# Row maxima 17 tiles ahead in a four-layer graph-attention kernel

**Trace summary.** The page is one execution under the profiler, slowest core; times in us unless marked ns, Lnnn a source line. Parts: engine busy times, 40 slices in busy tenths (PEclk is TensorE's granted clock), DMA queues, the critical chain, the costliest instruction groups (busy, mean ns, idle before and its releaser), DMA issues.

```text
span 3527.1 us, 86381 instructions
## 1 busy us (share of the span) xinstructions
PE 3265.5 (93%) x36768; PEld 1451.4 (41%) x36768; DVE 3075.5 (87%) x4892; ACT 2973.4 (84%) x2954; POOL 403.9 (11%) x414
## 2 busy tenths in 40 slices
PE   3899999999999998999999998889999999998998
PEld 2333333333333333444444343333444444444776
DVE  6989898898986899989988996998898889868887
ACT  1898778788787888999989998888999999887776
POOL 2001011010010421000000003410000000000233
PEclk8899999999999999999999999999999999999999
DMA  9998787787872121222222222212222222222773
GB/s 146 133 206 126 115 123 115 118 121 116 125 109 97 49 73 61 85 85 82 76 74 84 85 73 73 73 61 85 74 84 75 83 85 73 85 85 102 259 261 96
DMA packets 155715, 364.37 MB, mean 103 GB/s; under 512 B 48832, under 2 KB 118464, under 8 KB 122560
## 3 DMA queue, kind: packets, MB, share of 16 engines
q1 hardware_dynamic: 83616, 287.53, 23.1%
q0 software_dynamic: 67584, 67.12, 20.9%
q10 hardware_dynamic: 4128, 4.19, 0.6%
HBM read 490.80 MB, written 69.34 MB: 159 GB/s over the span
## 4 chain that ended last, share of the span: by engine, by line
PE 42%; DVE 19%; issue 19%; ACT 11%; DMA 7%; POOL 2%; SPq 0%; DVEq 0%; ACTq 0%; POOLq 0%
PE banks L1264 16%; PE banks L1251 10%; DVE scrap L820 9%; ACT prob L659 8%; PE banks L1272 5%; DMA row_scratch<-row_cols 5%; PE banks L1356 5%; DVE banks L906 4%; PE banks L1239 3%; ACT banks L648 3%; DMA rows<-row_scratch 2%; POOL e_small L553 1%; DVE part_max L820 1%; DVE adj_f L1063 0%; PE banks L1147 0%
## 5 line engine op out<-in xcount | busy, mean ns | idle before, releaser
L820 DVE CUSTOM_DVE_ANT_0 scrap<-t_row,ring 128x1024 int8<-128x1024 f32 x1536 | 1823.3, 1225 | 17.5 <-issue 7.5
L1264 PE MATMUL banks<-prob,h_mem 128*64 128x512 f32 x6144 | 1630.9, 611 | 43.7 <-ACT prob L659 24.0
L659 ACT ACTIVATE prob<-banks,at_col 128x1024 f32<-128x1024 f32 x944 | 1047.8, 1111 | 170.4 <-PE banks L1251 162.9
L648 ACT ACTIVATE banks<-rows,tb_col 128x1024 f32<-128x1024 f32 x944 | 1053.8, 1116 | 68.1 <-DMA rows<-row_scratch 57.6
L906 DVE SCALAR_TENSOR_TENSOR banks<-rows,nb_col 128x1024 f32<-128x1024 f32 x592 | 762.6, 1292 | 332.5 <-ACT prob L659 326.9
L1251 PEld LDWEIGHTS banks<-big_diag,ring 128*64 128x64 fp8e4 x24576 | 768.8, 110 | 686.0 <-issue 437.0
L1251 PE MATMUL banks<-big_diag,ring 128*64 128x128 bf16 x24576 | 980.8, 223 | 59.0 <-DVE banks L906 58.0
L659 ACT ACTIVATE prob<-banks,t_col 128x1024 f32<-128x1024 f32 x592 | 655.8, 1108 | 79.8 <-PE banks L1251 77.7
L1239 PEld LDWEIGHTS banks<-rows_sb,sel 3*128 3x128 bf16 x1888 | 89.2, 91 | 843.6 <-ACT banks L648 518.6
L1239 PE MATMUL banks<-rows_sb,sel 3*128 3x512 bf16 x1888 | 371.8, 390 | 63.8 <-ACT banks L648 62.6
L1264 PEld LDWEIGHTS banks<-prob,h_mem 128*64 128x64 f32 x6144 | 308.4, 137 | 161.4 <-ACT prob L659 109.2
(11 more groups left out here) (176 smaller groups left out, 909.3 us busy)
## 6 DMA issues: line engine op xcount, KB each, us to landing
ring<-mask_bytes SPq DMA_DIRECT2D x192, 1024.0 KB, 4.8
ring<-in_adj POOLq DMA_DIRECT2D x128, 512.0 KB, 12.5
mask_bytes<-ring SPq DMA_DIRECT2D x64, 1024.0 KB, 4.8
rows<-row_scratch SPq DMA_DIRECT2D x32, 512.0 KB, 5.7
out_x<-x_cur SPq DMA_DIRECT2D x8, 256.0 KB, 3.7
row_scratch<-row_cols SPq DMA_DIRECT2D x16, 8.0 KB
prob<-in_L_gnn_a SPq DMA_DIRECT2D x6, 0.2 KB, 7.1
prob<-in_L_gnn_W SPq DMA_DIRECT2D x3, 16.0 KB, 7.0
```

Of the source, the lines that this page charges most:

```text
L648: act.activation(z(k), rows[:, S % 2, 0, :], ACT.Relu, bias=tb_col[:, lp, jb:jb + 1]).then_inc(relu_score, 1)
L659: act.activation(prob[:, k % PROBS, :], z(k), ACT.Exp, bias=shift[:, lp, jb:jb + 1]).then_inc(exp_done, 1)
L820: dve.tensor_tensor_reduce(scrap[:, no % 2, :], t_row[:, W * c:W * c + W], chunk(g)[:, b, :], 1.0, -3.0e38, ALU.subtract, ALU.max, part_ma ...
L1264: last = pe.matmul(banks[F * h:F * h + F, 6, :], x_aug[:, jb, :], prob[:, k % PROBS, BANK * h:BANK * h + BANK], start=fresh, stop=False, s ...
```

**Starting point.**

| | before |
|---|---|
| median of 3 runs | 3541.24 us |
| profiled execution, its own time | 3528.94 us |
| its span | 3527.1 us |
| TensorE matmul busy | 3265.5 us (93%) |
| VectorE busy | 3075.5 us (87%) |
| ScalarE busy | 2973.4 us (84%) |
| row maxima (L820), VectorE | 1823.3 us in 1536 |
| chain of work that ended last | TensorE 42%, VectorE 19%, issue 19%, ScalarE 11%, DMA 7% |

**Computes.**

```python
def attention_layer(h, adj, W, a):        # layers 2, 3 (slopes 0.2, 0.01); layer 1 is much alike
    Wh = h @ W
    e = leaky_relu((Wh @ a1)[:, None] + (Wh @ a2)[None, :])
    attention = softmax(where(adj > 0, e, -9e15), axis=1)
    return elu(attention @ Wh)
# after each layer: x = layernorm(x + layer(x)); layer 4: relu(adj.T @ x @ U.T / degree)
```

**Modification.**

`AHEAD`, the number of a stripe's maxima that are taken one stripe earlier still, goes from 13 to 17, so in layers 2 and 3 a stripe's maxima end at tile 46 instead of 50. In stripe 7 of layers 1 and 2 the 56 + 17 maxima are dealt evenly over tiles 6 to 63; before, 56 stood in tiles 6 to 54 and 13 in tiles 55 to 63. The fills of `t_row` start every six tiles instead of seven. In stripe 0 of layers 2 and 3, 39 maxima of the next stripe stand in tiles 0 to 37, then the last eight of this stripe and of the next in tiles 38 to 50, and 17 of the stripe after from tile 47; before, 59 were dealt evenly over tiles 0 to 50, and 13 from tile 51.

```diff
-AHEAD = 13
-EARLY_CHUNKS = 57
+AHEAD = 17
+LAST_CHUNK_FROM = 38
+FIRST_DONE = 51
...
-    LAST_FIRST = 54
...
     def trow_at(u):
-        c = u // (SB - 1)
+        c = u // 6
         at = {0: 0, 2: 1, 4 if c == 0 else 3: 2}
-        return (c, at[u % (SB - 1)]) if c < NS - 1 and u % (SB - 1) in at else None
+        return (c, at[u % 6]) if c < NS - 1 and u % 6 in at else None
...
         if s == NS - 1:
             if L == LAYERS - 1:
                 return []
-            if u > LAST_FIRST:
-                return [(S + 2, n) for n in range(AHEAD) if LAST_FIRST + 1 + n * (TS - LAST_FIRST - 1) // AHEAD == u]
-            return [(S + 1, n) for n in range(SPLIT) if 6 + n * 7 // 8 == u]
+            jobs = [(S + 1, n) for n in range(SPLIT)] + [(S + 2, n) for n in range(AHEAD)]
+            return [job for i, job in enumerate(jobs) if 6 + i * (TS - 6) // len(jobs) == u]
...
-        if u >= TS - AHEAD:
-            return [(S + 2, u - TS + AHEAD)] if s < NS - 2 else []
+        next_stripe = [(S + 2, u - TS + AHEAD)] if u >= TS - AHEAD and s < NS - 2 else []
         if s > 0:
-            return [(S + 1, u + AHEAD)]
-        first = [(S + 1, n) for n in range(AHEAD, EARLY_CHUNKS)] + [(S, n) for n in range(SPLIT, TS)]
-        jobs = first + [(S + 1, n) for n in range(EARLY_CHUNKS, TS)]
-        return [job for i, job in enumerate(jobs) if i * (TS - AHEAD) // len(jobs) == u]
+            return next_stripe if u >= TS - AHEAD else [(S + 1, u + AHEAD)]
+        soon = [(S + 1, n) for n in range(AHEAD, SPLIT)]
+        late = [(S, n) for n in range(SPLIT, TS)] + [(S + 1, n) for n in range(SPLIT, TS)]
+        jobs = [job for i, job in enumerate(soon) if i * LAST_CHUNK_FROM // len(soon) == u]
+        jobs += [job for i, job in enumerate(late)
+                 if LAST_CHUNK_FROM + i * (FIRST_DONE - LAST_CHUNK_FROM) // len(late) == u]
+        return jobs + next_stripe
```

**After the run.** Run time stayed within half a per cent, up by 0.47%.

The changed kernel takes 3556.79 us (median of 6 runs, 3552.67 to 3559.82) against 3540.5 us (6 runs) of the kernel before: ratio 1.0047, 95% interval 1.0034 to 1.0060. It is slower by about 16 us.

A forecast was written before the change was run, and what follows sets the result against it. Tile time was taken as shared closely by TensorE, ScalarE and VectorE, plus row waits at stripe starts. Terms summed to +3 to +5 us, less what earlier fills may give back: 3543 us, range 3530 to 3556.

The forecast's parts named there:

- the earlier row columns bring nothing in inner stripes: Inner stripes, layers 2 and 3: columns done at 1631.57, store issued at 1637.60; earlier maxima leave the 52.0 us wait.
- inner stripes as zero: Inner stripes of layers 2 and 3 keep one maximum a tile, so they were counted as zero.
- each stripe 0 about +1 us: Stripe 0, layers 2 and 3: about -5 us in the first 38 tiles, +6 in tiles 38 to 50, perhaps +1.
- nothing is gained at the end of stripe 6: End of stripe 6: four maxima, about 1.3 us each, leave where VectorE is busy 15.21 of 34 us; no gain.
- the term for stripe 7: Stripe 7: four maxima enter where VectorE is busy 47.62 of 48 us; +3 us in layer 2, nothing in layer 1.
- which has more room: Layer 1's stripe 7: said to have more room than layer 2's, so nothing was counted for it.
- Even dealing there uses a little slack: Stripe 7: dealing the maxima evenly was to use a little slack; +3 us was counted for layer 2's.
- The forecast's strongest rival: Stripes 0 shorten by 5 us; late maxima and stripes 7's earlier row columns fall into waits: about 3530 us; faster had 0.28.

The follow-up runs named there:

- Another kernel with a lead of 13: The kernel before with 62 instead of 56 of stripe 7's 69 maxima in tiles 6 to 54, row fills every six tiles: 3529.53 us, ratio 1.0014.

**Why the prediction was wrong.**

The forecast was 3543 us, within 0.2% of before the likeliest, in a range of 3530 to 3556. The kernel took 3556.79 us, 16 more than before.

**The main cause.** The lead of 17 takes four row maxima out of stripe 6 of layers 2 and 3, where VectorE had time to spare, and puts four more into stripe 7 of layers 1 and 2, where it is nearly full (47.62 of 48 us in the middle). With the lead of 17 and the old dealing up to tile 54 the kernel took 12.7 us more than before (3536.24 against 3523.57 us on the chip of the experiments), and VectorE's busy time in layer 2's stripe 7 and the next stripe 0 rose from 247.46 to 252.65 us while its idle time stayed (31.9 and 32.6). With the lead alone put back to 13 the changed kernel took 3525.08 us there, 1.5 more than before, where the whole change costs 16 us; this run has fewer maxima ahead of tile 55 too (58 instead of 62), so it is the other one that parts the two causes.

**The second part** is even dealing. With the 69 maxima of before, but 62 instead of 56 of them ahead of tile 55, the kernel took 6.0 us more. The row store waits for the mask of tile 55, which came 7.1 us later in layer 2's stripe 7, and with seven maxima left behind it VectorE ran dry for 6.3 of the 10 us in which the rows arrived (none of them before). The two parts overlap: 12.7 and 6.0 make 18.7, and the change as a whole 16.

**Where the forecast held.**
- It said that the earlier row columns bring nothing in inner stripes, because the store waits for the mask of tile 55. The slack grew from 6.0 to 12.3 us and the row waits from 57.6 to 67.2 us in the profiled executions. With the store issued behind the load that waits for tile 47 instead, the waits for rows vanished from the page and the kernel took 63 us less than before.
- It counted inner stripes as zero: with leads of 13 and 17 on one chip, twelve of them took 1442.0 and 1443.3 us. Another kernel with a lead of 13 took 1433.9 for them, so this holds to some 8 us.
- It gave each stripe 0 about +1 us, -5 in the first 38 tiles and +6 in tiles 38 to 50. They took 1.1 and 1.2 us more: 4.2 and 6.3 us less between the masks of tiles 7 and 39, and 5.7 more from there to tile 55 in both. The window from which it read that VectorE is full in tiles 38 to 50 lies at tiles 46 to 55, though; four of the five maxima went to tiles 47 to 50, so the size came out all the same.
- It said that nothing is gained at the end of stripe 6: VectorE's busy time fell from 15.21 to 10.90 us of 34, and TensorE did 373 matmuls in both.

**The step that failed** is the sizing of the term for stripe 7: +3 us in layer 2 and nothing in layer 1, "which has more room". Four maxima into a full VectorE was the right mechanism; the traces show +9.0 us in layer 2's stripe 7 and +3.2 us in layer 1's, and with the four maxima alone the loss was 12.7 us. Three things were missed:
- "Even dealing there uses a little slack" counted on slack that took up nothing. Four maxima at 1.3 us are 5.2 us; layer 2's stripe 7 and the next stripe 0 show 4.8 us more VectorE work, and its idle time there grew too, from 31.9 to 37.3 us.
- The forecast knew that the store waits for tile 55 and used it for the inner stripes alone. In stripe 7 the change puts six more maxima ahead of that tile, which by themselves cost 6.0 us; the forecast has no term for it.
- Layer 1's stripe 7 has spare time in its middle, but in the 28 us around its end (from 1248) VectorE was busy for 26.57. Read as an average, the room was there; where the next stripe waits, it was not. With the lead of 17 and the old dealing, all 17 behind tile 54, layer 2's stripe 0 took 7.9 us more, 5.8 of them lost by the mask of its tile 7.

The forecast's strongest rival, about 3530 us, counted on earlier row columns of stripes 7, and they did come earlier: before, SyncE waited 4.1 us for them in layer 2's stripe 7 and 2.5 in layer 1's, after not at all. Most of it was given back: in layer 2's, stored 0.4 us behind the chunk load's issue instead of 4.6, the 8 KB took 13.7 us to the row loads instead of 10.6.

**What stays open.** Layer 2's stripe 7 took 149.36 us in the changed kernel and 145.06 with the same 62 maxima ahead of tile 55 and 69 in all. Of the 4.3 us between them, 2.9 had been lost when tile 55 was masked, and 1.4 lie in the row store's way to the row loads (13.7 against 12.3 us). In the first trace, not in the second, TensorE's clock was granted at half (0.50, that is 1.2 GHz) for some 10 us at 2229, after it had waited 2.1 us for VectorE's score, and the eight tiles in which that falls (32 to 39) took 22.3 us against 18.2, and 17.9 in the kernel before. So some 4 of the 9.0 us of this stripe may be the clock's; but these are single executions, on two chips, and it was not tried alone.

**What to carry to other kernels.**

Before work is moved to make a result ready sooner, look at what gates its use: here the row columns were done 6 us ahead of a store that stood behind another wait in the issuing engine's program, and moving that one line was worth more than any dealing of maxima tried here. Before work is moved between stages, draw up the busy engine's budget for the stage that gets it and for the one behind it; work taken from idle time and put into a full stage costs its full duration. A transfer's round trip is a place for work: here 13 maxima behind its gate filled it, seven left the engine dry, and 17 spilled into the next stage.

**What the runs showed of the hardware.**

The row wait at a stripe's start seems to cost more than itself. In the changed kernel a stripe of layer 2 began with its first score at 1542.34, when the rows had come. TensorE had been idle for 4.5 us when it went on at 1543.60, and the 10 us from 1542 show a granted clock of 0.66, a mixture of the two levels of 1.2 and 2.4 GHz:

```profile
1542.00:1552.00 10.00, 8.40 (x82) 4.09 (x82) 5.05 (x8) 8.31 (x9) 0.00 (x0) 0.66 0.29 120
```

With the store issued earlier the same stripe begins at 1535.34 without a wait, and TensorE stays at full clock with 118 matmuls instead of 82 in the 10 us from there:

```profile
1535.00:1545.00 10.00, 9.89 (x118) 4.21 (x114) 8.65 (x13) 10.00 (x12) 0.00 (x0) 1.00 0.29 107
```

The Trainium skill, "TensorE: Matmul & The Clock Gate", section "HAM oscillation — how this bites in real kernels", tells of the same: a wait for DMA between pieces of work lets the clock fall, and each next piece starts at the low one. These two windows agree (0.66 with the wait, 1.00 without). Over the whole execution the granted clock was 0.988 with the store issued earlier, against 0.975 in the changed kernel on the other chip, and the same 36768 matmuls took 3249.1 us of busy time instead of 3284.0. It fits a gain larger than the 67.2 us of waits: about 80 us against the changed kernel, an estimate that takes the latter as 1.0047 times 3523.57.

In the kernel before and the changed one an 8 KB store of row columns took 12.5 to 13.8 us from its issue to the row loads in inner stripes, where it is issued 0.4 us behind a 1 MB chunk load, and 10.4 to 11.9 us with the store issued earlier, 2.2 us behind such a load. In the kernel before, the two stores that waited for their row columns, issued 2.8 and 4.6 us behind one, took 10.8 and 10.6 us. The Trainium skill, "DMA: Bandwidth & Descriptors", section "Queues, rings and completion order", says that the descriptors of one ring are taken in ring order on each DMA engine. These times agree with a store that queues behind the chunk load, but what the store waits for inside the DMA engines no trace here shows.
